# Latent heads: the weighing of a head in two parts behind steps three and six instead of four parts behind steps two to five, sums copied and divided a step later

**Profile.** One profiled execution on the slowest core, in us unless ns is written; L12 is line 12 of the kernel. 1 busy time (PEld: TensorE's weight loads), 2 busy tenths in 40 slices (PEclk: granted clock), 3 DMA queues, 4 the chain that ended last, 5 costly groups with the idle time before them and its releaser, 6 DMA issues.

```text
span 3334.1 us, 40026 instructions
## 1 busy us (share of the span) xinstructions
PE 3120.8 (94%) x15324; PEld 2149.6 (64%) x15324; DVE 1855.2 (56%) x3021; ACT 1189.6 (36%) x2198; POOL 651.9 (20%) x998
## 2 busy tenths in 40 slices
PE   7999999999999999999999999789988889996996
PEld 5668767677767776776666666565656655555664
DVE  5996788558856866684311002773227556664113
ACT  4443323553354346332221221331224336552332
POOL 1306401100200010001100000340435322111454
PEclk8999999999999999999999999899999989997998
DMA  5200100020002001000100000002640011012633
GB/s 134 64 1 1 43 11 1 13 66 1 1 13 66 1 1 53 26 1 1 38 13 26 13 1 0 20 1 101 236 160 1 13 36 49 30 43 86 221 120 108
DMA packets 85395, 151.03 MB, mean 45 GB/s; under 512 B 26357, under 2 KB 62743, under 8 KB 80471
## 3 DMA queue, kind: packets, MB, share of 16 engines
q1 hardware_dynamic: 70327, 77.15, 7.4%
q0 software_dynamic: 14880, 71.33, 6.2%
HBM read 173.14 MB, written 17.56 MB: 57 GB/s over the span
## 4 chain that ended last, share of the span: by engine, by line
PE 77%; DVE 10%; ACT 4%; POOL 3%; issue 3%; DMA 2%; SPq 0%; ACTq 0%; POOLq 0%; DVEq 0%
PE psum L396 10%; PE psum L419 9%; PE psum L1688 7%; PE psum L1676 7%; PE psum L1350 6%; PE psum L1362 6%; PE psum L2177 5%; PE psum L2198 3%; PE psum L432 2%; PE psum L1045 2%; DVE row L3037 2%; PE psum L2781 2%; PE psum L2352 2%; PE psum L386 2%; PE psum L2825 2%
## 5 line engine op out<-in xcount | busy, mean ns | idle before, releaser
L396 PE MATMUL psum<-Vt,shared 128*128 128x256 f32 (+1 forms) x1600 | 366.3, 384 | 13.2 <-ACT shared L559 12.1
L419 PE MATMUL psum<-Kt,xnTt 128*128 128x512 f32 (+1 forms) x960 | 343.9, 508 | 0.5 <-ACT xnTt L504 0.5
L396 PEld LDWEIGHTS psum<-Vt,shared 128*128 128x128 f32 (+1 forms) x1600 | 298.8, 191 | 69.3 <-issue 31.6
L419 PEld LDWEIGHTS psum<-Kt,xnTt 128*128 128x128 f32 x960 | 179.4, 189 | 158.6 <-issue 153.4
L3037 DVE TENSOR_REDUCE row<-psum 128x1 f32<-128x128 f32 (+7 forms) x256 | 188.8, 754 | 113.0 <-PE psum L2783 112.6
L1362 PEld LDWEIGHTS psum<-expert_w,prep 128*128 128x128 f32 x1024 | 194.6, 190 | 78.1 <-issue 57.9
L1362 PE MATMUL psum<-expert_w,prep 128*128 128x256 f32 x1024 | 240.8, 379 | 0.0
L1350 PE MATMUL psum<-weights,expert_w 128*128 128x512 f32 x512 | 240.3, 593 | 0.0
L1250 DVE SCALAR_TENSOR_TENSOR bias<-Kt,small,bias 128x1232 f32<-128x1232 f32 x96 | 149.2, 1554 | 129.7 <-ACT Kt L1234 128.4
L595 DVE TENSOR_REDUCE row<-shared 128x16 f32<-128x1232 f32 x112 | 160.6, 1434 | 101.1 <-ACT shared L513 70.3
L1708 ACT ACTIVATE prep<-psum,fside 128x512 f32<-128x512 f32 x128 | 88.0, 687 | 344.9 <-PE psum L1676 344.9
(11 more groups left out here) (413 smaller groups left out, 6114.9 us busy)
## 6 DMA issues: line engine op xcount, KB each, us to landing
expert_w<-in_L_xattn_Wf SPq DMA_DIRECT2D x16, 512.0 KB, 5.6
weights<-q_parts SPq DMA_DIRECT2D x32, 144.0 KB
weights<-k_parts SPq DMA_DIRECT2D x96, 48.0 KB
weights<-in_L_xattn_Wk SPq DMA_DIRECT2D x4, 1024.0 KB, 4.9
weights<-in_L_xattn_Wv SPq DMA_DIRECT2D x4, 1024.0 KB, 7.1
weights<-in_L_xattn_Wq SPq DMA_DIRECT2D x4, 1024.0 KB, 5.4
weights<-in_L_xattn_Wo SPq DMA_DIRECT2D x4, 1024.0 KB, 5.3
weights<-in_L_ffn_w SPq DMA_DIRECT2D x8, 512.0 KB, 4.6
```

The lines of the kernel that those rows point to most:

```text
L396: ins = pe.matmul(o_bank(t), probT[0:rows, t % 2, c, :], Vt[0:rows, t // TB, c, :], start=(c == 0), stop=(c == CH - 1))
L419: ins = pe.matmul(flat[:, par * 3 * BANK + at:par * 3 * BANK + at + cols], xnTt[:, par, k, :], Kt[:, t // TB, k, src:src + cols], start=(k ...
```

**Old kernel.**

| | before |
|---|---|
| median of three runs | 3333.37 us |
| the profiled execution's own time | 3335.42 us |
| its span | 3334.1 us |
| granted TensorE clock, whole span | 0.973 |
| TensorE busy, whole span | 3120.8 us (94%) |
| 2700 to 2860 us: TensorE, VectorE, ScalarE busy | 150.98, 104.58, 92.26 us of 160 |
| 2860 to 3020 us: TensorE, VectorE, ScalarE busy | 152.24, 98.53, 97.68 us of 160 |
| chain that ended last: TensorE, VectorE, ScalarE | 77%, 10%, 4% of the span |

**Reference program.**

```python
h = _rmsnorm(x, g1)
c = h @ w_down
q = _rope(split(c @ wq), pos)          # 2 x 16 heads x 1024 x 8
k = _rope(split(c @ wk), pos)
v = split(c @ wv)
scores = jnp.einsum('bhqd,bhkd->bhqk', q, k) / jnp.sqrt(jnp.float32(HD))
scores = jnp.where(causal, scores, -jnp.inf)
attn = jax.nn.softmax(scores, axis=-1)
o = jnp.einsum('bhqk,bhkd->bhqd', attn, v)
...                                    # up projection, then the routed experts
```

**Modification.** The first part of the weighing (tiles 0 to 2) is called after the third step, the second part (tiles 3 to 7) after the sixth. Before, there were four parts (tiles 0 and 1, tile 2, tiles 3 and 4, tiles 5 to 7) after the second, third, fourth and fifth step. ScalarE's copy of bank 6 moves from the sixth to the seventh step, and the turn on TensorE and the division on VectorE from the seventh to the eighth. No matmul, copy or exponential is added or dropped.

```diff
@@ pe_latent
-                if j == 6 and h >= 1:
+                if j == 7 and h >= 1:
                     divide(h - 1)
-                if h >= 1 and 1 <= j <= 4:
-                    weigh(h - 1, *((0, 2), (2, 3), (3, 5), (5, 8))[j - 1])
+                if h >= 1 and j in (2, 5):
+                    weigh(h - 1, *((0, 3) if j == 2 else (3, TB)))
@@ act_latent
-                if h >= 1 and j == 5:
+                if h >= 1 and j == 6:
                     act.wait_ge(head_weighed, h)
@@ dve_latent
-                if h >= 1 and j == 6:
+                if h >= 1 and j == 7:
                     divide(h - 1)
```

**Estimate beforehand.** The prediction took TensorE to bound the heads: about 31 us saved by fewer turns, less 6 us of new waits on row maxima, leaves 25 us, hence 3308 us, with a range of 3296 to 3324 us.

**Effect.** Run time stayed within half a per cent, down by 0.34%.

The median of six runs is 3322.49 us (3313.59 to 3324.68), against 3333.77 us for the kernel before (now of six runs as well). The ratio is 0.9966, with a 95% interval from 0.9953 to 0.9979: faster by about 11 us, where 25 us had been forecast. The time lies inside the stated range, near its slow end.

What follows compares the result with a forecast made beforehand.

Steps and rivals of the forecast that it cites:

- TensorE sets the pace of the heads: In the stretch of the heads TensorE paces, 9.46 us a head; VectorE and ScalarE are busy about two thirds or less.
- A turn costs 0.49 us: On TensorE, idle time around each narrow part is the turning cost; two parts fewer save 0.98 us a head, about 31 us.
- The arithmetic stays: On TensorE in the heads, only how often it turns between full-width and narrow matmuls changes; no size given.
- 6 us go to new waits on row maxima: In the heads, TensorE reaches the row maxima sooner; 6 us of new waits, estimated from 15.2 us, come off the gain.
- Copy and division move along and cost nothing new: In the heads, copy and division stay two steps behind the end of the weighing and should add no cost.
- The way to the other side: VectorE and ScalarE run dry, then fall behind over five steps; a head grows 0.3 us, giving 3343 us; slower by over 0.3%: 0.08.

**Why the prediction was right in its direction and wrong in its size.**

Main cause. The change saves TensorE 0.67 us a head on the weighing, 0.46 us by two turns fewer between full-width and narrow matmuls and 0.21 us by fewer columns to stream, and gives 0.2 us back in new waits; a plain head went from 9.46 to 9.00 us. The kernel gained about 11 us (ratio 0.9966), not 25, since a turn there and back costs 0.23 us and not 0.49.

- **TensorE sets the pace of the heads, and fewer turns between full-width and narrow matmuls make it faster: right.** With one turn added to each head of the changed kernel, and nothing else changed, a plain head went from 9.00 to 9.23 us.
- **A turn costs 0.49 us, so two fewer save 0.98 us a head and 31 us in all: this is the step that failed.** I took the idle time before the weight loads on both sides of a narrow part as TensorE's loss. The added turn showed 0.41 and 0.16 us of such idle time and cost 0.23 us. The idle time before the next full-width weight load mostly passes while the last narrow matmuls stream: in the changed kernel narrow pairs begin 0.21 us apart, and the full-width matmul began 0.32 us after the last pair, under an entry of 0.41 us. Two turns are worth 0.46 us.
- **The arithmetic stays, so nothing else is gained on TensorE: missed, and by luck in the change's favour.** The four column groups of the narrow matmuls run side by side (in the changed kernel the matmuls of two of them begin together at 2802.68 us), and a part ends with its longest group. Before, the longest groups of the four parts added up to 512 + 256 + 384 + 384 = 1536 columns; in the two parts they are 768 + 640 = 1408. With the border moved by one tile, which brings the total back to 1536 at two turns a head, a plain head took 9.21 us: 0.21 us come from this. With the 0.46 us of the turns that is 0.67 us a head, 21 us over 32 heads instead of 31.
- **6 us go to new waits on row maxima: the size was about right, the kind was not.** A head lost 0.2 us of the 0.67, which is 6 us over 32 heads. But in a plain head the waits for row maxima fell, from 0.66 to 0.46 us; what came in is 0.33 us for the copied sums and 0.11 us for the ring of three banks.
- **Copy and division move along and cost nothing new: nearly right in time, by luck.** Two effects cancel. TensorE now waits for the copy of the sums, which stands behind the exponentials of the seventh step on ScalarE: with the copy and its turn on TensorE (the transpose) put back to their old steps, and the division left, a plain head took 8.84 us instead of 9.00. So the late copy costs 0.16 us a head. With the division put back too it took 8.98 us, and TensorE's entries for row maxima rose from 16.7 to 23.0 us: there the division stands on VectorE ahead of a maximum that TensorE waits for. So the division's later place is worth 0.14 us a head.
- **What the sum left out: the ends of the loop.** The stretch lost 9.8 us. From the first turn of the sums to the 29th, 28 heads with and without further work gained 12.5 us, 0.45 us each. Ahead of the first turn, which now stands a step later, 1.0 us was lost, and over the last three turns 1.7 us. Those last heads took 18.80 us before and 20.53 us after, with about 1.6 us of that from a fall of the granted clock to 0.50; with the copy and its turn at their old steps, and no fall of the clock, they took 18.25 us.
- **The way to the other side, a head grown by 0.3 us since VectorE and ScalarE run dry: did not happen.** They do run dry (VectorE idles 1.33 us before the maximum at 2804.03 us of the changed kernel), and TensorE then waits 0.46 us for row maxima, less than the 0.66 us of a plain head before.

The Trainium skill, "TensorE: Matmul & The Clock Gate" (Architectural detail: the array is 16× 32×32, not 1× 128×128, under Engine queue depths), says that TensorE can pull weight loads ahead of matmuls in flight. The trace agrees: in the narrow part at 2801.78 us of the changed kernel weight loads start at 2802.46 us, while matmuls begun at 2802.45 us (0.39 us) are in flight, and the matmuls that use them begin at 2802.68 us. The Trainium skill, "TensorEngine Tiling (Array Packing)" (Key Properties), says that changing the tiling mode drains the engine. The runs are in line with that, and give the price here: one more change there and back cost 0.23 us. That a drain makes up this time is not shown.

**What to carry to other kernels.**

Idle time before a weight load is not idle time of the array: before pricing a gap, look at how far apart the matmuls before it begin, and count from the last of them to the next matmul. With matmuls packed side by side in groups of columns, count the columns of the longest group of each part; where the parts are cut matters as much as how many there are. When several calls are moved together, move each back by itself before judging them: here the later copy cost 0.16 us a head and the later division was worth 0.14 us, and with both put back at once nothing showed.

**What the runs showed of the hardware that I had not expected.**

The granted clock fell from 1.00 to 0.50, which is 1.2 of 2.4 GHz, inside the last heads of the changed kernel (0.50 in the window 3000.00 to 3002.50 us), and a narrow part took 2.72 instead of 1.44 us. Before it TensorE had been waiting on ScalarE in several places, 0.79 us for the sums and 0.36 us for the ring among them, and was busy 3.81 of 5 us. In the trace of the kernel before the same heads ran at 1.00, though with waits too. With one turn added to each head of the changed kernel they had the same waits (0.79 and 0.36 us) and the same busy time (3.81 of 5 us), and the clock stayed at 1.00. The head with the fall took 9.08 us from one turn of the sums to the next, there 7.51 us. So the fall cost about 1.6 us, and these waits do not always bring it.

The changed kernel with copy, transpose and division put back to their old steps had two such falls in the middle of the heads. Two windows of its trace around the first (length; busy time and count of TensorE, its weight loads, VectorE, ScalarE and GpSimd; granted clock; DMA share and GB/s):

```profile
2761.00:2764.00 3.00, 1.91 (x16) 1.06 (x14) 2.93 (x7) 2.54 (x6) 0.00 (x0) 1.00 0.02 5
...
2767.00:2770.00 3.00, 3.00 (x20) 1.48 (x22) 1.64 (x4) 0.98 (x2) 1.47 (x2) 0.50 0.21 79
```

TensorE was busy 1.91 of 3 us, then the clock was 0.50, and that head took 15.57 us from one turn of the sums to the next, where the changed kernel's took 12.07. At the second fall (0.50 in the window 2802 to 2805 us) a head took 11.44 us instead of 9.74. Ahead of them TensorE waited 1.79 and 1.47 us for row maxima; the kernel before waited 1.79 us in the first of these heads (at 2765.13 us) with the clock at 1.00. With 3.5 and 1.7 us the falls are the greater part of why that kernel is, by its trace, slower in the heads as a whole (329.6 us against 326.1) with the same plain head.

The place of the copy alone does not decide it. With the copy late, the changed kernel and the one with the border moved by a tile (0.70 over the window 3005 to 3010 us) had a fall, the one with a turn added had none; with the copy early, the run above had two, the one with the division left behind the last maximum had none, nor had the kernel before. What brings a fall about stays open, as each kernel has a single trace.
